# Self attention's maximum is subtracted by one VectorE instruction instead of eight ScalarE instructions

## What was changed

The eight ScalarE activations that add nmax_s to the scores, and their waits, go; VectorE issues one tensor_tensor addition over all eight heads, with nmax_s broadcast along the keys, right after it has made nmax_s and before the cross attention's first maximum.

```diff
@@ ScalarE, step
-                if runs("self", i):
-                    wait(act, "s_max", n_s)
-                    wait(act, "s_tr", before("self", i))
-                    for h in range(H):
-                        z = nc.scalar.activation(z_s[:, h, :], SC[0][:, h // 4, (h % 4) * 2 * WIN:(h % 4 + 1) * 2 * WIN], ACT.Identity, bias=nmax_s[:, h:h + 1])
-                    z.then_inc(S["s_z"], 1)
@@ VectorE, step
                     nc.vector.tensor_scalar(nmax_s[:], rowmax[:], minus_sink[:], None, ALU.min).then_inc(S["s_max"], 1)
+                    wait(dve, "s_max", n_s)
+                    wait(dve, "s_tr", before("self", i))
+                    nc.vector.tensor_tensor(z_s[:].rearrange("p (b h) k -> p b h k", b=KV), SC[0][:, :, 0:4 * 2 * WIN].rearrange("p b (h k) -> p b h k", k=2 * WIN),
+                                            nmax_s[:].rearrange("p (b h a) -> p b h a", b=KV, a=1).to_broadcast([P, KV, 4, 2 * WIN]), ALU.add).then_inc(S["s_z"], 1)
```

## What the kernel has to compute

```python
scores = jnp.einsum('bhqd,bhkd->bhqk', q, k) / jnp.sqrt(jnp.float32(HD))
scores = jnp.where(mask, scores, FP16_MIN)
m = jnp.maximum(scores.max(axis=-1, keepdims=True), sink_bias)
e = jnp.exp(scores - m)
sink = jnp.exp(sink_bias - m)
attn = e / (e.sum(axis=-1, keepdims=True) + sink)
```

## Where the time went without the edit

| | |
|---|---|
| time, median of 3 runs | 1210.58 us (1210.16 to 1210.66) |
| profiled execution's span | 1207.0 us |
| PE (TensorE matmul) busy | 1071.8 us (89%) |
| DVE (VectorE) busy | 925.2 us (77%) |
| ACT (ScalarE) busy | 777.0 us (64%) |
| POOL (GpSimd) busy | 547.2 us (45%) |
| L602 ACT, z_s from PS and nmax_s, x512 | 112.0 us, 337 ns each |
| L746 DVE, z_x from PS and max_x, x128 | 147.7 us, 1154 ns each |

### One profiled run, no edit

The page is one execution under the profiler, slowest core; times in us unless marked ns, Lnnn a source line. Parts: engine busy times, 40 slices in busy tenths (PEclk is TensorE's granted clock), DMA queues, the critical chain, the costliest instruction groups (busy, mean ns, idle before and its releaser), DMA issues.

```text
span 1207.0 us, 43962 instructions
## 1 busy us (share of the span) xinstructions
PE 1071.8 (89%) x13539; PEld 754.3 (62%) x13540; DVE 925.2 (77%) x2684; ACT 777.0 (64%) x2332; POOL 547.2 (45%) x1110
## 2 busy tenths in 40 slices
PE   4899999999999999999999999999998578888920
PEld 2567676676776766667676676776766356665610
DVE  2488888888888888888888888888888534444538
ACT  3677777777777777777777777777775234444410
POOL 1144444444444444444444444444443337777740
PEclk9999999999999999999999999999999779999975
DMA  4000000000000000000000000000001033333349
GB/s 163 10 15 20 19 17 17 22 17 17 17 21 17 17 19 19 17 17 19 19 17 17 21 17 17 17 21 17 15 16 50 27 93 104 105 105 104 103 139 318
DMA packets 69215, 55.17 MB, mean 46 GB/s; under 512 B 10432, under 2 KB 63424, under 8 KB 69184
## 3 DMA queue, kind: packets, MB, share of 16 engines
q1 hardware_dynamic: 50944, 31.58, 9.1%
q0 software_dynamic: 8704, 17.91, 4.3%
q10 hardware_dynamic: 9536, 5.30, 1.5%
HBM read 32.66 MB, written 24.20 MB: 47 GB/s over the span
## 4 chain that ended last, share of the span: by engine, by line
PE 54%; issue 16%; DVE 16%; DMA 3%; SPq 2%; DVEq 2%; ACT 1%; POOL 1%; POOLq 0%; ACTq 0%
PE PS L395 10%; PE PS L375 6%; PE PS L352 5%; DVE rden_x L769 5%; PE PS L364 5%; PE PS L532 4%; PE PS L478 3%; PE PS L459 2%; PE PS L483 2%; PE PS L461 2%; PE PS L470 2%; PE PS L400 2%; PE PS L464 2%; PE PS L554 2%; PE PS L373 2%
## 5 line engine op out<-in xcount | busy, mean ns | idle before, releaser
L962 POOL TENSOR_SCALAR var_ln<-mv_ln 128x1 f32<-128x1 f32 x192 | 36.3, 189 | 360.2 <-DVE mv_ln L731 355.9
L994 POOL DMA_INDIRECT sent_rows<-rows_sent,row_i x128 | 130.5, 1019 | 89.3 <-DVE row_i L847 65.2
L1008 POOL DMA_INDIRECT made_rows<-rows_out,rows_in x144 | 137.8, 957 | 66.5 <-issue 37.3
L746 DVE TENSOR_TENSOR z_x<-PS,max_x 128x960 f32<-128x960 f32 x128 | 147.7, 1154 | 8.2
L739 DVE TENSOR_REDUCE max_x<-PS 128x8 f32<-128x960 f32 x128 | 147.8, 1155 | 3.6 <-PE PS L352 3.4
L591 ACT ACTIVATE e_x<-PS 120x512 f32<-120x512 f32 x256 | 141.0, 613 | 8.9 <-PE PS L364 2.2
L364 PE MATMUL PS<-pack_first,z_x 128*120 128x128 f32 x1024 | 143.6, 273 | 0.0
L352 PE MATMUL PS<-k_x,q_x 32*128 32x480 f32 x512 | 139.3, 621 | 1.7 <-ACT z_s L602 1.0
L602 ACT ACTIVATE z_s<-PS,nmax_s 128x64 f32<-128x64 f32 x512 | 112.0, 337 | 14.3 <-DVE nmax_s L758 14.3
L965 POOL TENSOR_TENSOR rstd_ln<-var_ln,minus_half 128x1 f32<-128x1 f32 x192 | 106.3, 554 | 30.0 <-POOL var_ln L962 29.8
L364 PEld LDWEIGHTS PS<-pack_first,z_x 128*120 128x120 f32 x1024 | 117.7, 138 | 0.4 <-issue 0.4
(11 more groups left out here) (149 smaller groups left out, 2508.2 us busy)
## 6 DMA issues: line engine op xcount, KB each, us to landing
rows_in<-sent_rows SPq DMA_DIRECT2D x144, 64.5 KB
back<-made_rows SPq DMA_DIRECT2D x32, 256.0 KB, 5.2
X<-x SPq DMA_DIRECT2D x64, 64.0 KB, 1.7
out<-X ACTq DMA_DIRECT2D x32, 128.0 KB, 5.1
ctx_now<-ctx SPq DMA_DIRECT2D x64, 60.0 KB, 1.8
made_rows<-rows_out,rows_in POOLq DMA_INDIRECT x144, 2.3
w_up<-gate_up SPq DMA_DIRECT2D x1, 2048.0 KB, 7.9
sent_rows<-rows_sent,row_i POOLq DMA_INDIRECT x128, 2.4
```

The costliest lines, as they stand in the source:

```text
L746: nc.vector.tensor_tensor(z_x[:, part, :].rearrange("p (b h) k -> p b h k", b=2), SC[1 - half][:, :, 0:4 * SK].rearrange("p b (h k) -> p b ...
L994: nc.gpsimd.indirect_dma_start(sent[:, :], bass.IndirectOffsetOnAxis(row_i[:, s:s + 1], 0), rows_sent[:, s, :], None).then_inc(S["f_sent"] ...
L1008: nc.gpsimd.indirect_dma_start(made[:, :], bass.IndirectOffsetOnAxis(rows_in[:, u, a, D:W].bitcast(U32), 0), rows_out[:, u, a, :], None).t ...
```

## On the chip

New time over old: 1.0171, so slower.

| | before | after |
|---|---|---|
| median, us | 1210.37 (4 runs, 1210.08 to 1210.66) | 1231.88 (4 runs, 1230.61 to 1233.74) |
| span of the profiled execution, us | 1207.0 | 1231.9 |

The ratio is 1.0171, with a 95% interval of 1.0154 to 1.0188: the change costs 21.5 us. The direction was forecast; the size, 1,247 us with a range from 1,236 us, was not.

The account below looks back on a forecast made before the run. VectorE and TensorE, handing the path to each other, were taken to bound the steady loop: 0.72 us added less 0.17 us hidden, 0.55 us times 64 steps, 35 us or a little more, giving 1,247 us, range 1,236 to 1,262.

Parts of the forecast that it names:

- VectorE and TensorE hand the path to each other: Steady decoder loop, 14.15 us a step: VectorE runs nearly gapless from rowmax to X; L459 waits for X, 0.23 us idle.
- the inserted instruction costs 0.72 us: VectorE's added 128x512 addition, between rowmax and X: 0.69 us as for rowmax, plus 0.03 us handover from nmax.
- 0.17 us hides behind the router product: Between z_x and the logit copy: the copy waits for L400 anyway, so 0.17 us of VectorE's delay is hidden.
- the net cost of 0.55 us a step: Steady loop: the added VectorE instruction's 0.72 us, less 0.17 us hidden behind TensorE, lengthens each step by 0.55 us.
- all 64 steps pay: Decoder tile loop: the net 0.55 us was multiplied by 64 steps, giving 35 us.
- ScalarE's eight instructions were off the path: Steady loop: removing them takes 1.75 us a step off ScalarE, which is not on the VectorE and TensorE path.
- The small gain that was allowed for: Second cross scores (L352), which also need z_s, would start only about 0.1 to 0.2 us earlier, L400 holding TensorE.
- the logit copy, coming later, delays the shared expert's product behind it (L406): After the router product: the later copy delays L406, but TensorE's own idle before L459 takes that up.
- put on top: Added to the 35 us for 64 steps: a little more if the gap before the logit copy is not fully used.

## Review

### Why the prediction was right in direction and too high in size

**What the time did, and why.** The kernel went from 1210.37 to 1231.88 us because VectorE got 0.75 us more to do in the stretch of a step at whose end TensorE waits for it; 0.43 us of that came through, in 59 steady steps, 25.4 us, and a faster filling of the pipeline gave 2.1 us back. It was shown directly: with the old ScalarE instructions kept and a VectorE addition of the same size into an unused tile, each of the steady steps took 14.58 us, as in the changed kernel, against 14.15 us before, and the kernel 1237.69 us. With the subtraction removed from both engines the step stayed at 14.15 us (1205.45 us in all, the gain being in the first steps). The 1.75 us that ScalarE no longer spends buys nothing in the steady loop.

**That VectorE and TensorE hand the path to each other, and TensorE's self attention product L459 waits for VectorE's write of X.** Right. TensorE's idle time before L459 grew from 0.23 to 0.66 us, and that 0.43 us is the growth of the step.

**That the inserted instruction costs 0.72 us.** Nearly right: 0.69 us for the instruction, as estimated from rowmax and z_x, and 0.75 us as the start of max_x after nmax_s went from 0.15 to 0.90 us. The Trainium skill, "VectorE: DVE Perf Modes", section "The TRN2 errata", gives an fp32 tensor_tensor addition of N columns (N + 151) / 0.96 ns, 691 ns for 512. By that page the trace agrees: 0.69 us, reading PSUM, and 0.69 us also for the scratch addition that read SBUF.

**That 0.17 us hides behind the router product.** The size was right: from the subtraction z_x to the logit copy, which waited for the router product, it was 1.25 us and became 1.07 us. But it is not the whole slack, and this is the first step that failed: the net cost of 0.55 us a step, which measured 0.43 us. The prediction took the start of rowmax as fixed at the end of the self scores. It started 0.18 us after them before and 0.07 us after them in the changed kernel, and with the addition behind it this gain of 0.11 us counted. Another 0.02 us came off between logit and X (4.73 to 4.71 us). So 0.75 - 0.18 - 0.11 - 0.02 = 0.44 us; measured 0.43. A smaller load fitted in whole: a VectorE addition of 64 columns instead of 512, which took 0.29 us of its queue, left the step at 14.15 us and the kernel at 1209.75 us, no measurable difference. With the full addition done twice the step grew by another 0.60 us, to 15.18 us.

**Why rowmax is earlier is open.** In the kernel before, the 0.18 us stood only in the steps that VectorE entered by a turn of its loop; where the steps are written out one after the other it was 0.06 to 0.07 us. So the turn held rowmax there, and not the self scores. With 14 already met waits ahead of the loop, and nothing changed inside it, the old kernel too had the 0.07 us, but its step stayed at 14.15 us, since the cross scores held the next VectorE instruction. With 17 such waits taken away from the changed kernel the 0.07 us stayed. The layout of the instruction stream has an effect, then, but the place of the loop alone does not decide it. That the changed kernel got the shorter turn, and with it 0.11 us a step, is luck as far as these runs show: without it the same sum gives 0.55 us, the figure of the forecast.

**That all 64 steps pay.** This is the second step that failed. 59 steps paid, 25.4 us in all. In the filling of the pipeline, where the chain of self attention stands alone, one VectorE instruction in the place of eight ScalarE instructions is an advantage: the first four intervals from one tile's rowmax to the next took 51.38 instead of 53.47 us. The timeline of the first tile before the change:

```profile
17.69 1.74 ACT L602 ACTIVATE z_s<-PS,nmax_s 128x64 f32<-128x64 f32 x8 [3.54 <-DVE nmax_s L758]
...
19.48 1.11 PE L411 MATMUL PS<-pack_first,z_s 128*128 128x128 f32 x4 [2.85 <-ACT z_s L602]
```

and after it:

```profile
18.14 0.69 DVE L755 TENSOR_TENSOR z_s<-PS,nmax_s 128x512 f32<-128x512 f32 x1
...
18.89 1.11 PE L411 MATMUL PS<-pack_first,z_s 128*128 128x128 f32 x4 [1.80 <-DVE z_s L755]
```

TensorE's wait for z_s is 1.05 us shorter in this tile. With the addition put on VectorE for an unused tile and the eight ScalarE instructions kept, the same four intervals took 54.32 us, and with the subtraction on neither engine 47.67 us. That points to the ScalarE instructions as what is saved here; the single intervals vary too much from kernel to kernel to show more. With 0.43 us for 59 steps and 2.1 us gained in the filling the sum would have been 1210.6 + 25.4 - 2.1 = 1233.9 us, against 1231.88 us measured.

**That ScalarE's eight instructions were off the path.** Right in the steady loop. The small gain that was allowed for, the second cross scores starting 0.1 to 0.2 us earlier, was not there: they start 0.33 us after the router product starts, both before (512.01 - 511.68) and after (509.15 - 508.82), so z_s was not what they waited for. The eight took 1.75 us for 64 columns each. The Trainium skill, "ScalarE: Activation LUTs", section "What ACT_TABLE_LOAD costs", puts an ACTIVATE with a per-partition bias at about 280 ns + 0.833 ns per column, 333 ns for 64, with some 93 ns overlap back to back. The trace agrees on the single instruction, 337 ns on average, and not on the overlap: eight in 1.75 us overlap by about 135 ns each, (8 x 337 - 1750) / 7.

**That the logit copy, coming later, delays the shared expert's product behind it (L406).** Not here: L406 started 1.00 us after the second cross scores both before (513.01 - 512.01) and after (510.15 - 509.15). It waited for the copy, 0.40 us, only when the addition was done twice.

**That the end lies at 1,247 us.** 64 x 0.55 us was 35 us, and about 1 us was put on top; the steps gave 25.4 us, and the filling took 2.1 us off. Of the 15 us by which the forecast was too high, some 7 are the 0.12 us a step that was not there, some 3 the five steps that did not pay, 2 the filling and 1 what was put on top; the other 2 are left unexplained, within what executions of one kernel differ by. The range began at 1,236 us, so it left hardly any room for slack further up VectorE's queue.

### What to carry to other kernels

The work an engine has in all does not tell whether it can take more: ScalarE lost 110 us, VectorE gained 36 us, and the kernel lost 21.5 us, because VectorE's 0.75 us fell into the stretch of the step that TensorE waits for, and about 0.3 us of it found slack. Before moving work between engines, follow one step from wait to wait, and count the slack at every place on the receiving engine's way where another engine can hold it, also ahead of the inserted instruction; here 0.29 us was free, 0.75 us cost 0.43 us, and the next 0.61 us cost 0.60 us. Count filling and draining steps apart, since another wait ends last in them.

### What the runs showed of the hardware

- An fp32 VectorE addition of 128x512 elements with a broadcast second operand took 0.69 us whether its first operand lay in PSUM or in SBUF. Two in a row started 0.61 us apart.
- The first VectorE instruction of the step loop started 0.18 us after TensorE's last matmul of the self scores in two kernels and 0.07 us after it in six, with other instruction streams on VectorE. In the two, steps outside the loop had 0.06 to 0.07 us as well, so the 0.11 us went with the turn of the loop. Fourteen already met waits ahead of the loop were enough to go from one to the other; what decides it was not settled.
- The stretch from the last tile's rowmax to the end, nearly the same code in all, took from 302.0 to 306.3 us in the profiled executions of the eight kernels, so some microseconds between single runs say nothing here, while the steady steps of one kernel repeat within 0.05 us.
